# The fifth outer product of layer two computed as seven inner products, and VectorE's order in the rounds

## The diff under test

P5 becomes an inner round like P6, P7, P3 and P4. It gets its sums of weights (made by GpSimd in layer one, stored, and loaded in three pieces), four inner sums of the activations on VectorE in each block, three forks on ScalarE, and steps 1 to 7 and v on TensorE; its banks are added by `take_both` in four additions (each into both row halves of the output) where `take_whole` used two. The two scratch buffers for inner sums go by turns over the five rounds, and some small tiles move into `r3` to make room. In each round VectorE's order was inner sums, bias, takes of the round before; it becomes takes, bias, inner sums, with `bias(b, 1, 0)` between two takes of P3.

```diff
@@ -24,7 +24,7 @@
-TWO = ("P6", "P7", "P3", "P4")
+TWO = ("P6", "P7", "P5", "P3", "P4")
...
@@ -533,12 +535,21 @@
+    made = [(b, k) for b in range(NG) for k in ("P6", "P7", "P5", "P3", "P4")]
+
+    def made_in(b, k):
+        return scr[made.index((b, k)) % 2]
+
+    def made_before(b, k):
+        m = made.index((b, k)) - 2
+        return made[m] if m >= 0 else None
...
@@ -1129,16 +1152,17 @@
         def inner_all(b, k):
 
-            if k in ("P3", "P4"):
-                v.wait_ge(pe_o, stepped[rnd(b, "P6" if k == "P3" else "P7"), "3"])
-            elif b > 0:
-                v.wait_ge(pe_o, stepped[rnd(b - 1, "P3" if k == "P6" else "P4"), "3"])
+            p = made_before(b, k)
+            if p is not None:
+                v.wait_ge(pe_o, stepped[rnd(*p), "3"])
             if k == "P6":
...
+            elif k == "P5":
+                done(b, "S1")
...
@@ -1184,21 +1208,34 @@
+        def take_both(b, which):
+
+            R = rnd(b, "P5")
+            v.wait_ge(pe_o, stepped[R, {"A": "2", "E": "5", "D": "4", "CB": "v"}[which]])
+            v.wait_ge(v_o, took[R, which] - 1)
+            if which == "A":
+                v.wait_ge(p_u, 3 * b + 2)
+            if which in "AD":
+                x = bank(obank(R, which), 256).unsqueeze(1).to_broadcast([128, 2, 256])
+                t = xo[:, :, "AD".index(which), 512:768]
+            elif which == "E":
+                x = bank(obank(R, "E"), 256).unsqueeze(1).unsqueeze(1).to_broadcast([128, 2, 2, 256])
+                t = xo[:, :, :, 768:1024]
             else:
-                v.wait_ge(p_u, 3 * b + 2)
-                t = xo[:, :, r, 512:1024]
-                v.tensor_tensor(t, t, bank(obank(R, which)).unsqueeze(1).to_broadcast([128, 2, 512]), ALU.add).then_inc(v_o, 1)
+                x = ps8[:, obank(R, "C"):obank(R, "B") + 1, 0:256].unsqueeze(1).to_broadcast([128, 2, 2, 256])
+                t = xo[:, :, :, 768:1024]
+            v.tensor_tensor(t, t, x, ALU.add).then_inc(v_o, 1)
...
@@ -1235,28 +1272,25 @@
             inner_all(b, "P7")
-            take_whole(b, "X", "A")
-            take_whole(b, "X", "C")
+            take_whole(b, "A")
+            take_whole(b, "C")
             sum4(b)
+            for which in ("A", "E", "D", "CB"):
+                take(b, "P6", which)
             bias(b, 0, 1)
-            take(b, "P6", "A")
-            take(b, "P6", "E")
-            take(b, "P6", "D")
-            take(b, "P6", "CB")
+            inner_all(b, "P5")
+            for which in ("A", "E", "D", "CB"):
+                take(b, "P7", which)
+            bias(b, 1, 1)
             inner_all(b, "P3")
-            bias(b, 1, 1)
-            take(b, "P7", "A")
-            take(b, "P7", "E")
-            take(b, "P7", "D")
-            take(b, "P7", "CB")
+            for which in ("A", "E", "D", "CB"):
+                take_both(b, which)
             inner_all(b, "P4")
+            for which in ("A", "E"):
+                take(b, "P3", which)
             bias(b, 1, 0)
-            take_whole(b, "P5", "A")
-            take_whole(b, "P5", "C")
-            take(b, "P3", "A")
-            take(b, "P3", "E")
-            take(b, "P3", "D")
-            take(b, "P3", "CB")
+            for which in ("D", "CB"):
+                take(b, "P3", which)
             if b + 1 < NG:
                 sum3(b + 1)
                 bias(b + 1, 0, 0)
...
@@ -1459,9 +1493,12 @@
             fork(b, "P7", "7")
+            fork(b, "P5", "1")
             load_h(b + 1, "A22", "P7", "v")
+            fork(b, "P5", "6")
+            fork(b, "P5", "7")
             fork(b, "P3", "1")
-            load_h(b + 1, "A11", "P5", "c")
+            load_h(b + 1, "A11", "P5", "v")
```

More of the change, by code:

```diff
@@ L97, in build_program @@
     r2 = sb("r2", [128, 9216], F32)
-    r3 = sb("r3", [128, 2304], F32)
+    r3 = sb("r3", [128, 2560], F32)
     b1l = sb("b1l", [128, 32], F32)
@@ L114, in build_program @@
     mrow = sb("mrow", [128, 32], F32)
-    zrow = sb("zrow", [128, 32], F32)
-    rz = sb("rz", [128, 32], F32)
+    zrow = r3[:, 2528:2560]
+    rz = r3[:, 2496:2528]
     thr = sb("thr", [128, 4], F32)
-    acc = sb("acc", [128, 64], F32)
+    acc = r3[:, 2432:2496]
     csum = sb("csum", [128, 2], F32)
-    ones = sb("ones_sb", [128, 128], F32)
+    ones = r3[:, 2304:2432]
     wq = w1s[:, 0:16384].bitcast(BF16)
@@ L170, in build_program @@
            "P4": xnt[:, 8192:11264].bitcast(FP8)}
+    opn = {k: [t[:, m * 2048:(m + 1) * 2048] for m in range(3)] for k, t in opn.items()}
+    opn["P5"] = [r2[:, 0:512].bitcast(FP8), r2[:, 512:1024].bitcast(FP8), r3[:, 2048:2560].bitcast(FP8)]
     opv = {"P1": r2[:, 3072:4096].bitcast(F16), "P2": r2[:, 6144:7168].bitcast(F16), "P6": r2[:, 7168:8192].bitcast(F16),
@@ L451, in eighths @@
         return t11, t12, t21, t22
-    inner = ("P6", "P7", "P3", "P4")
+    inner = ("P6", "P7", "P3", "P4", "P5")
     source = {"P6": w2t2, "P7": w2qs[0, 1], "P3": w2qs[1, 1], "P4": w2t4, "P5": w2t1}
@@ L540, in build_program @@
         sums += [(b, "P7.1"), (b, "P7.2"), (b, "P7.4"), (b, "P7.3"), (b, "S4")]
-        sums += [(b, k + "." + i) for k in ("P3", "P4") for i in "1243"]
+        sums += [(b, k + "." + i) for k in ("P5", "P3", "P4") for i in "1243"]
         sums += [(b + 1, "S3")] if b + 1 < NG else []
@@ L648, in load_op, with load_opv, load_rest @@
                 sp.dma_start(opq[k], wb_h.ap()[m * 128:(m + 1) * 128, 0:8192]).then_inc(d_op[k], 16)
-            if k in TWO:
-                m = stored[k]
-                sp.dma_start(opn[k], wb_h.ap()[m * 128:(m + 1) * 128, 8192:14336]).then_inc(d_op[k], 16)
+                if k == "P5":
+                    sp.dma_start(opn[k][2], wb_h.ap()[m * 128:(m + 1) * 128, 12288:14336]).then_inc(d_op[k], 16)
+                else:
+                    for n in range(3):
+                        sp.dma_start(opn[k][n], wb_h.ap()[m * 128:(m + 1) * 128, 8192 + n * 2048:10240 + n * 2048]
+                                     ).then_inc(d_op[k], 16)
+            if k != "P5":
+                load_opv(k)
+        def load_opv(k):
             m = int(k[1]) - 1
             sp.dma_start(opv[k], wvb_h.ap()[m * 128:(m + 1) * 128, :]).then_inc(d_op[k], 16)
+        def load_rest():
+            m = stored["P5"]
+            sp.wait_ge(v_c, 2 * NR)
+            for n in range(2):
+                sp.dma_start(opn["P5"][n], wb_h.ap()[m * 128:(m + 1) * 128, 8192 + n * 2048:10240 + n * 2048]
+                             ).then_inc(d_op["P5"], 16)
+            load_opv("P5")
         begun = 0
@@ L675, in sync_prog @@
                 if (i, v) == (13, 0):
-                    sp.wait_ge(d_wb, 16 * 9)
+                    sp.wait_ge(d_wb, 16 * 10)
                     sp.wait_ge(d_wvb, 16 * 7)
-                    for k in ("P1", "P2", "P6"):
+                    for k in ("P1", "P2", "P6", "P5"):
                         load_op(k)
@@ L706, in sync_prog @@
         load_xo(0, 0, 1)
-        load_op("P5")
+        load_rest()
         load_xo(0, 1, 1)
@@ L782, in inner_sums @@
             if n > 0:
-                gp.wait_ge(d_wb, 16 * (2 * n + 1))
+                gp.wait_ge(d_wb, 16 * 2 * n)
             b11, b12, b21, b22 = eighths(source[inner[n]])
@@ L791, in inner_sums @@
                                      ).then_inc(p_in, 1)
-            if n == 0:
-                store_op("P5")
             gp.wait_ge(p_in, 8 * n + 8)
@@ L807, in load_wv @@
         def load_wv():
-            gp.wait_ge(d_wb, 16 * 9)
+            gp.wait_ge(d_wb, 16 * 10)
             for j in range(NJ):
@@ L830, in pool_prog @@
                 outer_sum(i - 2)
-            elif i < 10:
+            elif i < 11:
                 inner_sums(i - 6)
-                if i == 9:
+                if i == 10:
                     load_wv()
-            elif i == 10:
+            elif i == 11:
                 value_sums()
@@ L959, in final @@
             own.settle()
-            own.mark(v.tensor_reduce(zrow[:], zc3, axis=AX.X, op=ALU.add))
+            own.mark(v.tensor_reduce(zrow, zc3, axis=AX.X, op=ALU.add))
             own.settle()
-            own.mark(v.reciprocal(rz[:], zrow[:]))
+            own.mark(v.reciprocal(rz, zrow))
             own.settle()
-            v.tensor_tensor(rr[:, b * 32:b * 32 + 32], zrow[:], rz[:], ALU.mult).then_inc(v_fin, 1)
+            v.tensor_tensor(rr[:, b * 32:b * 32 + 32], zrow, rz, ALU.mult).then_inc(v_fin, 1)
         def second_half(o):
@@ L969, in second_half @@
                           wkf[o // 4][:, (o % 4) * 1024 + 512:(o % 4) * 1024 + 1024]).then_inc(v_wk, 1)
-        own.mark(v.memset(ones[:], 1.0))
+        own.mark(v.memset(ones, 1.0))
         for o in range(8):
@@ L1120, in inner_sum @@
                                   for r in range(2) for kk in range(2))
-            m = 0 if k in ("P6", "P3") else 1
-            s1, s2, s4 = (scr[m][:, n * 1024:(n + 1) * 1024].rearrange("p (t c) -> p t c", t=8) for n in range(3))
```

(35 more changed lines are left out.)

## The program it belongs to

```python
xn = layernorm(x)                                   # rows of 1024
A = softmax(tril((xn@Wq + bq) @ (xn@Wk + bk).T) / 32, axis=2)
att = einsum('bqk,bql->bql', A, xn@Wv + bv)         # A's row sum times V
h = gelu(xn @ ternary(W1).T + b1)                   # 4096 wide
out = x + att + h @ ternary(W2).T + b2
```

## Baseline

| what | before |
|---|---|
| median of three runs | 2467.7 us (2465.94 to 2784.71) |
| the profiled execution, its own time | 2463.64 us |
| its span on the slowest core | 2462.1 us |
| PE busy | 2435.7 us, 99% |
| DVE busy | 1807.6 us, 73% |
| ACT busy | 954.0 us, 39% |
| POOL busy | 850.1 us, 35% |
| PE in the chain that ended last | 96% |

### Profiler output for the unedited kernel

The page is one execution under the profiler, slowest core; times in us unless marked ns, Lnnn a source line. Parts: engine busy times, 40 slices in busy tenths (PEclk is TensorE's granted clock), DMA queues, the critical chain, the costliest instruction groups (busy, mean ns, idle before and its releaser), DMA issues.

```text
span 2462.1 us, 49722 instructions; the slowest of 8 cores (2455.2 to 2462.1 us)
## 1 busy us (share of the span) xinstructions
PE 2435.7 (99%) x17248; PEld 1668.1 (68%) x17248; DVE 1807.6 (73%) x2457; ACT 954.0 (39%) x2261; POOL 850.1 (35%) x769
## 2 busy tenths in 40 slices
PE   7999999999999999999999999999999999999999
PEld 3544444544444888888888888666667767676766
DVE  4766887778687576677776665888888887887777
ACT  4666565444444555555555556101001000001000
POOL 1011110001120465545552210545554455555444
PEclk9999999999999999999999999999999999999999
DMA  9578876555334455777985652854444444455452
GB/s 289 180 224 229 249 224 174 182 153 162 110 129 125 142 164 159 202 218 207 225 248 177 190 195 91 282 170 165 154 155 163 164 175 155 170 168 170 165 174 76
DMA packets 200052, 440.22 MB, mean 179 GB/s; under 512 B 54352, under 2 KB 67168, under 8 KB 187008
## 3 DMA queue, kind: packets, MB, share of 16 engines
q1 hardware_dynamic: 134752, 270.73, 35.8%
q0 software_dynamic: 23584, 85.56, 11.5%
q10 hardware_dynamic: 41472, 80.75, 10.0%
HBM read 282.29 MB, written 146.31 MB: 174 GB/s over the span
## 4 chain that ended last, share of the span: by engine, by line
PE 96%; DVE 1%; DMA 1%; SPq 1%; issue 1%; ACT 0%; POOL 0%; DVEq 0%; ACTq 0%; POOLq 0%
PE ps L1622 30%; PE ps L1515 18%; PE ps L1761 16%; PE ps L1670 13%; PE ps L1502 9%; PE ps L1765 4%; PE ps L1677 3%; PE ps L1612 2%; DMA xnt<-wqt 1%; PE ps L1521 0%; PE ps L1479 0%; SPq L575 0%; DMA w1s<-bv_r 0%; POOL w1s L844 0%; SPq L573 0%
## 5 line engine op out<-in xcount | busy, mean ns | idle before, releaser
L1622 PE MATMUL ps<-xnt,w1s 128*128 128x256 bf16 (+1 forms) x3840 | 478.2, 273 | 0.3 <-DVE ps L1060 0.2
L1515 PE MATMUL ps<-xnt,r 128*128 128x512 bf16 (+3 forms) x2304 | 460.9, 361 | 0.0
L1060 DVE COPY ps<-ps 128x512 f32<-128x512 f32 x360 | 250.4, 699 | 245.6 <-PE ps L1622 244.5
L1406 ACT ACTIVATE r<-ps,b1l 128x256 f16<-128x256 f32 x896 | 351.0, 480 | 201.1 <-DVE ps L1064 201.1
L1622 PEld LDWEIGHTS ps<-xnt,w1s 128*128 128x128 fp8e4 x3840 | 375.3, 98 | 45.1 <-issue 1.3
L844 POOL TENSOR_TENSOR w1s<-w1s 128x256 f32<-128x256 f32 x256 | 276.2, 1111 | 319.7 <-DMA w1s<-x 227.1
L1515 PEld LDWEIGHTS ps<-xnt,r 128*128 128x128 bf16 x2304 | 219.6, 98 | 234.1
L1622 PE MATMUL ps<-xnt,w2s 128*128 128x256 f16 (+1 forms) x2880 | 373.2, 273 | 0.5 <-DVE ps L1060 0.5
L1670 PE MATMUL ps<-r,xnt 128*128 128x512 fp8e4 x1536 | 347.2, 379 | 0.0
L1425 ACT ACTIVATE ps<-ps 128x256 f32<-128x256 f32 x192 | 70.7, 368 | 659.9 <-PE ps L1761 393.5
L1622 PEld LDWEIGHTS ps<-xnt,w2s 128*128 128x128 fp8e4 x2880 | 281.7, 98 | 33.6 <-issue 1.0
(11 more groups left out here) (146 smaller groups left out, 2947.9 us busy)
## 6 DMA issues: line engine op xcount, KB each, us to landing
hs<-r SPq DMA_DIRECT2D x60, 1024.0 KB, 8.0
xnt<-hs ACTq DMA_DIRECT2D x60, 1024.0 KB, 5.9
w1s<-x SPq DMA_DIRECT2D x64, 512.0 KB, 4.3
out<-w1s SPq DMA_DIRECT2D x64, 512.0 KB, 4.0
r<-x SPq DMA_DIRECT2D x61, 512.0 KB, 6.8
w2s<-w1t POOLq DMA_DIRECT2D x32, 512.0 KB, 6.6
xs<-xnt SPq DMA_DIRECT2D x16, 1024.0 KB, 4.8
w2s<-w2t POOLq DMA_DIRECT2D x32, 512.0 KB, 5.5
```

The source lines that it names most:

```text
L1060: v.tensor_copy(bank(fbank(R, dst)), bank(fbank(R, src))).then_inc(v_k, 1)
L1406: a.activation(h_place(i, t, g, h), w, AF.Gelu, bias=b1l[:, t + 16 * g:t + 16 * g + 1]).then_inc(a_g, 1)
L1515: m = t.matmul(b, qt[:, o:o + 128], xnt[:, c * 4096 + j * 512:c * 4096 + j * 512 + w], start=j == 0, stop=j == NJ - 1)
L1622: k = t.matmul(bank(fbank(R, which))[:, q * 256:(q + 1) * 256], w[:, j, f * 128:(f + 1) * 128], x[:, j, :], start=fresh and q == 0 and j = ...
```

## Measured

The edit cost 0.51% of the run time.

The changed kernel takes 2480.02 us (median of five runs) against 2467.7 us: the ratio is 1.0051, 95% interval 1.0031 to 1.0070. It is slower by half a per cent. In some runs of these kernels one die or both worked at a lower granted clock and took longer; every ratio, and every time called undisturbed, leaves those runs out. Undisturbed, the kernel before took 2465.53 to 2467.7 us and the changed one 2477.44 to 2480.28 us.

The account below looks back on a forecast made before the run. The prediction took TensorE to set the pace: 0.81 us saved a block, 13 us in all, less about 5 us given back in waits, gave 2460 us, between 2452 and 2473; within 2% had a chance of 0.96.

Parts of the forecast that it names:

- TensorE's gain: P5 on TensorE: 8.64 us becomes 7.83 us, saving 0.81 us a block, 13 us in all, if TensorE never waits.
- VectorE's load: VectorE in each block: four more inner sums and dearer additions add 5.2 us, from 46.7 of 57 to 52 of 56.
- That fits: VectorE's 52 us of work was said to fit in a 56 us block, though five inner rounds now follow each other.
- the 5 us given back: Whole kernel: some blocks lose a few tenths of a microsecond, about 5 us in all.
- bank E of P5: The tight spot: its addition waits behind GpSimd's four additions on the other quarter, which wait for a later bias.
- the later last bias: End of each block: the last bias comes later, and with it GpSimd's work for the next block; no separate size.
- GpSimd's four additions: On the other quarter, ahead of the addition of bank E of P5: 1.0 us each.
- The strongest way to the other side: VectorE and GpSimd 1.5 us behind every block; TensorE waits for bank E or P3's inner sums; 24 us waits, near 2479.

## Afterwards

### Why the prediction missed

The likeliest time was given as 2460 us, between 2452 and 2473; measured were 2480.02 us. The main cause of the slower time: with P5 by inner products VectorE is busy about 3.5 us longer in each block, and its path from the end of one P4 to the additions that free TensorE's banks, with GpSimd's additions beside or in it, is now about 1.5 us longer than TensorE's own work. That is lost in each of 16 blocks and takes back more than the 0.8 us a block that the inner form saves. TensorE's idle time in 880 us of layer two rose from 2.1 to 22.1 us, all of it waits for banks that VectorE had not emptied.

- TensorE's gain, put at 0.81 us a block and 13 us in all, was right. With GpSimd's running sum cut to a quarter of its columns TensorE waited 0.5 us for VectorE in 880 us, a block took 56.6 us instead of the 57.4 before the change, and the kernel was 0.53% under the kernel before, which is 13 us.
- VectorE's load was put at 52 of 56 us, with the words "That fits". As busy time this was too high: VectorE was busy for 49.6 us of a block of 58.2 (750.26 us in 880), up from 46.2 of 57.4, so by 3.5 us and not 5.2. In the new order the biases fell from 928 to 751 ns and the inner sums, over all their tiles, from 937 to 872 ns. The step that failed is the one that followed: a busy share under 100% was taken to mean that VectorE would be late only in some blocks, and by tenths of a microsecond. Of its 8.6 us of idle time a block 4.8 us were waits for GpSimd and some 2.4 us gaps of about 0.2 us between its own dependent instructions, and none of it could be spent where it was late.
- So the mis-sized term was the 5 us given back. It was 25 us: the blocks took 58.2 us, where they took 56.6 with the running sum cut.
- The places were named rightly in part. One was bank E of P5, whose addition waits behind GpSimd's additions of the running sum: a stall of 0.7 us in each block, once 1.3. Another was the later last bias: 3.4 us of wait for GpSimd's addition of b2. That wait delayed the takes of the next block, and so bank A for step 1 of P7, a stall of about 0.7 us a block that the prediction had not named. Moving this one bias ahead of the inner sums of P4 took away wait and stall and gave 2467 to 2473 us (ratio to the kernel before 1.0014), some 9 of the 25 us.
- GpSimd's four additions were counted at 1.0 us each, the mean of the kernel before. In the two sets on the path an addition took 1.1 us before and after (4.38 and 4.44 us for four), so this was a slip of 0.4 us a set, too small to explain the miss. The set after the last bias went from 2.79 to 5.28 us, because in the new order VectorE makes the next block's outer sums beside it.
- The strongest way to the other side (VectorE and GpSimd 1.5 us behind in every block, near 2479 us) is what happened, with its mechanism, except that the inner sums of P3 were never late: the stalls were for banks. It deserved to be the centre: every block runs the same program, so what is late in one is late in every other, as the 15 stalls in 15 blocks show.

Neither half of the change is the culprit by its name. The new order with P5 left whole had the ratio 0.9999: VectorE waited 4 us a block for GpSimd, but had the time. P5 by inner products in the old order took 2476.96 us in a single run, with TensorE waiting for bank E in every block and VectorE almost never for GpSimd; there the path was VectorE's own work, with longer biases in the place of the waits. And with P5's inner sums on VectorE cut to an eighth the kernel took 2454 to 2460 us although all waits for GpSimd stayed, because one stretch of the path, from a bias to the takes of P7, fell from 6.10 to 4.43 us. With GpSimd's running sum cut instead, two such stretches lost 2.6 us together, 1.4 of them waits and about 1.0 inner sums that ran faster beside less of GpSimd's work. What is shown is that the added inner sums and GpSimd's additions share one path, and that taking 1.7 us or more off it, by less work on either engine, ends the stalls. It was not tried whether an order exists that keeps all the work and gets all of it back. Both cuts also change how much the two engines slow each other, so how the 1.5 us divide between added work and mutual slowing is open.

### What to carry to other kernels

When work moves from the engine that sets the pace to a neighbour, don't compare the neighbour's busy share with 100%. Walk its order once around the loop, from the event that lets it start to the event that the pace-setter needs, with every wait for a third engine in it and with the durations that hold beside what runs at that moment; compare that length with the pace-setter's own time between the same two events. If it is longer by a microsecond in one turn of the loop, it is so in every turn: here 1.5 us in each of 16 blocks, with VectorE busy for only 85% of the time.

### What the runs showed of the hardware

Instructions of VectorE and GpSimd that both read two inputs from SBUF slow each other here, and by different amounts. GpSimd's four additions of 128x256 take 2.77 to 2.79 us beside additions from PSUM and beside very short sums, 3.67 us where part of the time is beside biases, and 4.37 to 4.44 us beside full inner sums (5.28 us beside the outer sums that follow the last bias). An inner sum of 128x1024 in f16 takes 0.68 to 0.69 us when GpSimd stands still and mostly 0.89 to 1.21 us when it works; one of 128x128 takes 0.22 us, and 0.51 to 0.76 us beside GpSimd; a pair of biases takes 1.41 us or up to 2.34 us. Four additions with one operand in PSUM are the same either way: 2.52 us while GpSimd stood still (at 2091.48 us after the change) and 2.53 us while it worked (at 2100.02 us). The Trainium skill, page "SBUF — State Buffer", section "Who interferes with whom", says that a VectorE instruction with two SBUF inputs contends with a GpSimd instruction that reads SBUF, and that one with at most one SBUF input outside the 2-port modes does not. By that rule, the trace agrees: inner sums and biases pay, takes from PSUM don't.
